# Three pairs of fields picked by one-hot matmuls in place of four, and another order of the first loads

### Which function is being tuned?

```python
e = jnp.stack([tbl_0[ids[:, 0]], ..., tbl_39[ids[:, 39]]], axis=1)   # 2048 x 40 x 64
p, q = e[:, rowidx], e[:, colidx]                                    # all 780 pairs i < j of fields
z = jnp.einsum('bie,fie,bif->bi', p, param, q)                       # param: 64 x 780 x 64
h = jnp.concatenate([z, dense_ctx], axis=1)                          # 2048 x 796
h = jnp.maximum(h @ W_top1 + b_top1, 0.0)                            # 512
h = jnp.maximum(h @ W_top2 + b_top2, 0.0)                            # 256
y = h @ W_top3                                                       # 1
```

### What was edited?

Pairs 0, 2 and 3 are picked, and pair 5 is gathered like the others. The first six pairs are asked for at given steps, pairs 1 and 3 go through the PSUM bank of z_ps, which the sums do not use before these pairs are copied. Table 1 is loaded ahead of the first weights, the identity after the id rows are converted, fewer warm matmuls run, and SyncE sends one weight load for each landing (two at one place).

```diff
-HOT_PAIRS = (0, 2, 3, 5)
-HOT_FIELDS = (1, 6, 7, 16, 19, 22, 24, 25)
+HOT_PAIRS = (0, 2, 3)
+HOT_FIELDS = (1, 6, 7, 16, 19, 22)
...
-HOT_AT = (0, 0, 1, 3)
-WARM_MATMULS = (9, 2)
+HOT_AT = (0, 0, 0)
+EARLY_AT = (0, 0, 0, 1, 2, 4)
+IN_Z = (1, 3)
+WARM_MATMULS = (4, 1)
...
-LOAD_AFTER = [(n, 2) for n in range(1, WHOLE) for _ in range(1 + (n % 2 == 0))]
-LOAD_AFTER += [(n, halves) for n in range(WHOLE, len(GATHER_PAIRS)) for halves in ((1, 2) if n < len(GATHER_PAIRS) - 2 else (2,))]
+LOAD_AFTER = [(n, 2) for n in range(1, WHOLE) for _ in range(1 + (n == 5))]
+LOAD_AFTER += [(n, halves) for n in range(WHOLE, len(GATHER_PAIRS)) for halves in (1, 2)]
...
 def pair_position(p):
-
+    if p < len(EARLY_AT):
+        return EARLY_AT[p]
...
+        def pair_bank(p):
+            return z_ps if p in IN_Z else x_ps
+
+        def bank_free(p):
+            return max((q + 1 for q in range(p) if (q in IN_Z) == (p in IN_Z)), default=0)
...
             load_hot(0)
+            load_hot(1)
+            wait_gathered(sp, 0, 2)
             load_w(0)
-            wait_gathered(sp, 0, 2)
-            load_hot(1)
             load_hot(2)
...
                 load_w(c)
-                if c == 1:
-                    load_hot(3)
...
-            act.dma_start(ident[:], identity).then_inc(ident_loaded, DMA)
-            act.dma_start(two[:], ones_two).then_inc(patterns_loaded, DMA)
             act.wait_ge(hot_ids_loaded, DMA)
             for o in range(len(HOT_PAIRS) - 1):
                 nc.scalar.activation(hot_ids_row[:, o, :], hot_ids_later[:, o, :], ACT.Copy).then_inc(hot_ids_float, 1)
+            act.dma_start(ident[:], identity).then_inc(ident_loaded, DMA)
+            act.dma_start(two[:], ones_two).then_inc(patterns_loaded, DMA)
...
-                if p > 0:
-                    pe.wait_ge(pair_copied, p)
+                if bank_free(p):
+                    pe.wait_ge(pair_copied, bank_free(p))
...
-                if j == 0:
-                    pe.wait_ge(hot_ids_ready, len(HOT_PAIRS) - 1)
+                if j < len(HOT_PAIRS) - 1:
+                    pe.wait_ge(hot_ids_ready, j + 1)
...
                 if r == 0:
                     pe.wait_ge(patterns_loaded, DMA)
+                    pe.wait_ge(pair_copied, max(IN_Z) + 1)
```

More of the change, by code:

```diff
@@ L348, in copy_pair @@
                 act.wait_ge(pair_transposed, p + 1)
-                nc.scalar.activation(fields(p), x_ps[:], ACT.Copy).then_inc(pair_copied, 1)
+                nc.scalar.activation(fields(p), pair_bank(p)[:], ACT.Copy).then_inc(pair_copied, 1)
             act.dma_start(hot_ids_later[:].rearrange("p o x -> p (o x)"), hot_ids).then_inc(hot_ids_loaded, DMA)
             act.dma_start(hot_rows_sb[:], hot_rows).then_inc(hot_rows_loaded, DMA)
-            act.dma_start(ident[:], identity).then_inc(ident_loaded, DMA)
-            act.dma_start(two[:], ones_two).then_inc(patterns_loaded, DMA)
             act.wait_ge(hot_ids_loaded, DMA)
@@ L447, in pick_pair @@
                     for f, rows in ((0, low), (1, high)):
-                        mm = nc.tensor.matmul(x_ps[rows, :], tab[:, o, f, k, :], hot[:, k, f, :],
+                        mm = nc.tensor.matmul(pair_bank(p)[rows, :], tab[:, o, f, k, :], hot[:, k, f, :],
                                               start=(k == 0), stop=(k == HOT_K - 1))
@@ L457, in transpose_pair @@
                     pe.wait_ge(gathered[i], (GATHER_PAIRS.index(p) + 1) * DMA)
-                if p > 0:
-                    pe.wait_ge(pair_copied, p)
+                if bank_free(p):
+                    pe.wait_ge(pair_copied, bank_free(p))
                 for b in range(BT):
-                    mm = nc.tensor.transpose(x_ps[:, b * P:b * P + P],
+                    mm = nc.tensor.transpose(pair_bank(p)[:, b * P:b * P + P],
                                              nat[:, p % NAT_SLOTS, b, :, :].rearrange("p f e -> p (f e)"), ident[:])
```

### Where does the old version spend its time?

The page is one execution under the profiler, slowest core; times in us unless marked ns, Lnnn a source line. Parts: engine busy times, 40 slices in busy tenths (PEclk is TensorE's granted clock), DMA queues, the critical chain, the costliest instruction groups (busy, mean ns, idle before and its releaser), DMA issues.

```text
span 200.5 us, 4196 instructions; the slowest of 8 cores (194.3 to 200.5 us)
## 1 busy us (share of the span) xinstructions
PE 192.3 (96%) x1844; PEld 129.2 (64%) x1844; DVE 134.3 (67%) x155; ACT 16.7 (8%) x38; POOL 63.0 (31%) x70
## 2 busy tenths in 40 slices
PE   7996598999999999999999999999999999999995
PEld 6553355666666667666676676666667677777782
DVE  0645724985697778797887878786887898880010
ACT  4401000000010000100000000000000000000011
POOL 4453754653564453455333445100000000000000
PEclk9969999999999999999999999999999999999999
DMA  5863765243464354456544444079100000000000
GB/s 70 248 151 93 223 199 116 61 147 101 123 186 144 69 198 119 124 142 184 150 114 125 118 121 122 16 225 319 42 0 3 2 0 3 0 3 0 0 0 0
DMA packets 7717, 20.35 MB, mean 102 GB/s; under 512 B 2434, under 2 KB 2579, under 8 KB 7572
## 3 DMA queue, kind: packets, MB, share of 16 engines
q1 hardware_dynamic: 5216, 17.89, 29.3%
q0 software_dynamic: 2048, 2.10, 6.0%
q10 hardware_dynamic: 436, 0.11, 0.3%
HBM read 20.09 MB, written 0.00 MB: 100 GB/s over the span
## 4 chain that ended last, share of the span: by engine, by line
PE 94%; another core or an unknown queue 3%; ACT 1%; issue 0%; POOL 0%; POOLq 0%
PE u L484 47%; PE z_ps L502 21%; PE x_ps L448 6%; PE u L514 6%; PE x_ps L462 4%; PE u L520 3%; PE z_ps L508 2%; PE u L559 2%; PE u L524 1%; ACT q_sb L349 1%; PE u L527 1%; PE u L565 1%; ACT h L372 0%; ACT y_row L374 0%
## 5 line engine op out<-in xcount | busy, mean ns | idle before, releaser
L416 DVE TENSOR_TENSOR prod<-u,q_sb 128x1024 f32<-128x1024 f32 x90 | 105.3, 1219 | 34.9 <-PE u L484 33.3
L484 PE MATMUL u<-q_sb,w_sb 64*128 64x256 f32 x800 | 99.4, 389 | 4.2 <-ACT q_sb L349 4.2
L484 PEld LDWEIGHTS u<-q_sb,w_sb 64*128 64x128 f32 x800 | 73.4, 186 | 26.8 <-issue 12.8
L326 POOL DMA_INDIRECT nat<-in_tbl,ids_sb x64 | 62.3, 974 | 63.8 <-DMA nat<-in_tbl,ids_sb 52.5
L502 PE MATMUL z_ps<-prod,two 128*32 128x256 f32 x720 | 46.6, 382 | 0.0
L502 PEld LDWEIGHTS z_ps<-prod,two 128*32 128x32 f32 x720 | 22.0, 109 | 18.9 <-issue 4.6
L349 ACT ACTIVATE q_sb<-x_ps 128x256 f32<-128x256 f32 x20 | 7.7, 385 | 109.1 <-PE x_ps L462 71.1
L448 PE MATMUL x_ps<-hot,tab 128*64 128x256 f32 x128 | 16.4, 414 | 0.1
L448 PEld LDWEIGHTS x_ps<-hot,tab 128*64 128x64 f32 x128 | 9.5, 147 | 6.6 <-issue 2.9
L396 DVE TENSOR_SCALAR hot<-hot_ids_sb,hot_rows_sb 128x512 f32<-128x512 f32 x24 | 10.8, 497 | 4.2 <-PE x_ps L448 3.2
L514 PE MATMUL u<-z_t,w_sb 128*128 128x256 f32 x56 | 12.6, 383 | 0.0
(11 more groups left out here) (23 smaller groups left out, 27.4 us busy)
## 6 DMA issues: line engine op xcount, KB each, us to landing
w_sb<-in_w_loads SPq DMA_DIRECT2D x25, 512.0 KB
tab<-in_hot_tables SPq DMA_DIRECT2D x4, 512.0 KB
w_sb<-in_w SPq DMA_DIRECT2D x1, 1792.0 KB, 10.6
nat<-in_tbl,ids_sb POOLq DMA_INDIRECT x64
w_sb<-in_w SPq DMA_DIRECT2D x1, 512.0 KB, 10.6
hot_ids_int<-in_first_ids SPq DMA_DIRECT2D x1, 256.0 KB
ident<-in_identity ACTq DMA_DIRECT2D x1, 64.0 KB
ids_sb<-in_ids SPq DMA_DIRECT2D x1, 40.0 KB, 1.9
```

The lines of the kernel that those rows point to most:

```text
L326: nc.gpsimd.indirect_dma_start(out=nat[:, p % NAT_SLOTS, b, f, :], out_offset=None, in_=tables[2 * p + f], in_offset=bass.IndirectOffsetOn ...
L416: nc.vector.tensor_tensor(prod[:, n % PROD_SLOTS, :, j - first, :, :].rearrange("p a h x -> p h a x"), u[:, s, :, :].rearrange("p h (a x) ...
L484: mm = nc.tensor.matmul(u[:, s, h, half * B:half * B + B], w_sb[rows, c % W_SLOTS, at, half, :], q_sb[rows, e // 2, e % 2, :], start=True, ...
```

### How fast was the old version?

| | us |
|---|---|
| time, median of 3 runs (205.08 to 205.86) | 205.49 |
| time of the profiled execution | 202.25 |
| its span, slowest core (core 5) | 200.5 |
| spans of cores 0 to 3 | 194.3 to 194.8 |
| TensorE busy (core 5) | 192.3 |
| VectorE busy | 134.3 |
| GpSimd busy | 63.0 |
| pick matmuls (L448), 4 pairs | 16.4 |
| transposes (L462), 16 pairs | 7.0 |

### What happened to the run time?

Run time went up by 1.1%.

The changed kernel took 206.06 us (median of 21 executions, 202.96 to 229.97), the kernel before 205.49 us in the same measurement (21 executions). The ratio is 1.0114, with a 95% interval of 1.0072 to 1.0156: slower by 1.1%, where 203.0 us had been forecast. The ratio compares executions in which no die was disturbed, so it is not the quotient of the two medians. The profiled execution took 204.73 us with a span of 202.9, against 202.25 and 200.5 before.

What follows compares the result with a forecast made beforehand. TensorE was taken to bound the kernel, nearly gap-free from about 38 us; 6 us won, 3.5 us lost waiting for gathered pairs, 2.5 us gained: 205.5 to 203.0 us, 8 times in 10 between 200.0 and 206.3.

Steps and rivals of the forecast that it cites:

- TensorE alone could come some 6 us earlier: Head: one pick, seven warm matmuls, one spread and copy waits removed, transposes added; TensorE some 6 us earlier.
- the seventh landing takes it back: Pair 9, now seventh gathered, lands later: core 5's gain capped at about 2.5 us, core 0 some 3 us later.
- one weight load per landing: Core 0's head: landings 2 to 3 us earlier, some 7 us apart instead of 8 to 9, pair 9 near 56.3.
- The step that failed was the last: All cores come to pace by the gathers at the head; slowest core, 200.5 us before, ends near 198.
- the gain of 2.5 us on one late core: Core 5, pair 9: landing at 55.92 us against transposes at 58.39 before; about 2.5 us, taken as the kernel's gain.
- The other side: Head: landings stay far apart, pair 9 waits until 58.8 us, granted clock falls; 207.0 us, chance of slower 0.19.

Runs made afterwards that it cites:

- the long warm-up: Changed kernel with nine and two warm matmuls again in place of four and one; first pick took 3.67 us, pair 9 came at 53.59 us on core 1.

### Why was the prediction wrong?

The main cause of the measured outcome: with pair 5 gathered, every later pair stands one place further back in GpSimd's line, and the program runs at the pace of that line until pair 9, the seventh pair to land. On the earlier die all that TensorE saved is spent waiting for landings. With the wait between gathers loosened, the cores of the die that ends earlier went from 196.9 to 187.9 us (the other die went from 201.6 to 220.1 us, so the kernel as a whole became slower); with the fourth pick put back and all else of the change kept, no gathered pair was waited for and the kernel measured 0.9984 times the time before (0.9890 to 1.0078); with the fourth pick taken from the old kernel and nothing else, it measured 1.0103 (0.9992 to 1.0214), beside 1.0082 (1.0024 to 1.0140) for the whole change on the same chip. These intervals overlap, and the medians over all executions of that set (204.67, 205.44 and 204.18 us, 204.77 before) do not order the kernels so. An earlier, shorter measurement, of the fourth pick put back and of the fourth pick taken from the old kernel, had ratios of 1.0132 and 0.9881, the other way round, although the executions behind the second took 202.83 to 205.22 us against 200.67 and 202.34 before; the spans of the cores agree in both. So the line of gathers explains why nothing was gained. The loss on top of that arises behind pair 9, on the die that ends later.

Point by point:

- That TensorE alone could come some 6 us earlier was right. With the gathers loosened, pair 9 was transposed at 46.4 to 48.8 us on the earlier die, against 53.3 to 53.8 us before. (The change takes away six of the eleven warm matmuls, not seven as was counted.)
- That the seventh landing takes it back was right, and its time nearly so: pair 9 was forecast near 56 us and came between 53.4 and 57.6 us on the eight cores. The earlier die was to end about 3 us later for it, at 197.3 us. Its median core ended at 196.9 us in the first set, but at 194.9 and 195.1 in two more sets of the same kernel, against 195.2 before.
- That one weight load per landing brings landings closer together was not borne out: three picks in the old order, with two loads at every second landing, had pairs 6.8 and 6.9 us apart, and the changed kernel 6.9. Pair 9's own landing, behind the one place with two loads, took 7.79 us in the changed kernel at the median of the cores.
- The step that failed was the last: "So all cores come to pace by the gathers at the head, and the slowest, 200.5 before, ends near 198." It took the gain of 2.5 us on one late core for a gain of the kernel, as if everything behind pair 9 took as long as before. It did not. On the die that ends later, which held the slowest core in every execution, pair 9 came at 53.4 to 55.9 us, no later than forecast, but the rest took 144.9 to 148.8 us, against 141.6 to 144.3 us on the later die before. The slowest core ended at 202.9 us.
- The other side was named in part: the granted clock did fall in the gaps. All eight cores ran for a spell at half clock between 33 and 73 us, where before none did behind 15 us. Such a spell ahead of pair 9 costs nothing, since the next wait takes it up; behind it, two cores of the earlier die lost 1.6 us each. With the waits filled by matmuls of zeros, 69% of the earlier die's cores kept the full clock, against 12% without. The 207 us named for this side lie near the measured 206.06, but by luck: the landings did not stay as far apart as feared, and the time was lost elsewhere.

The traces show where the time behind pair 9 goes on the later die. Without a loss this part takes 141.0 us; on cores 0 to 3 of the changed kernel it took 5.9, 7.3, 3.9 and 7.8 us more. TensorE stood idle there for 4.8, 4.3, 1.5 and 4.8 us, each time waiting for VectorE or ScalarE; a half-clock spell took 1.7 us on cores 1, 2 and 3; 0.7 to 1.3 us remain unexplained. On the later die before, TensorE idled for 2.7, 0, 0 and 0.4 us. The idle time goes with three picks: it is 0.8 us before (mean of the later die's cores in the profiled execution), 1.4 and 2.8 in two runs with the fourth pick put back, and 3.3 to 4.8 in the seven profiles of kernels that pick three and keep the gathers' waits, with the old order, the long warm-up and the filled waits too. So do the spans: over all executions the later die's median core ends at 199.1 us before, at 199.3 and 199.8 with four picks in the new order, and between 200.4 and 201.6 in the kernels of that last kind.

VectorE starts late on that die because results of TensorE reach it late, and this goes with the gathers. Between 14 and 64 us 17 products of the changed kernel began more than 0.6 us after all that they needed had ended by its record, all on the later die and each 1.0 to 1.7 us after the end of a gather, 16 of them the last of four; before there were 14, 0.6 to 1.5 us after one. No run changes the spacing of the gathers alone while keeping their waits, so that the gathers hold the results up is not shown, and why only one die does it is open.

### What carries over to other kernels?

Work taken off the busiest engine and given to a serial line of transfers lengthens that line for everything behind it: before the trade, set the time of each later landing, one place on, beside the time at which the faster engine will ask for it. A transfer line with a fixed pace takes up lost time ahead of its last binding landing and none behind it, so a core's lateness is only "absorbed" when it arises ahead of that point. And forecast the slowest core from its own die, behind the change as well as at it: a gain on one late core is no gain of the kernel.

### What was not expected of the hardware?

- With four gathers under way at once, one die ran 7 us faster than before and the other over 20 us slower, in all six executions: 187.9 against 220.1 us. On the slow one TensorE's instructions came one at a time, and for 20 us none is recorded on core 0; they went on towards the end of a 2.9 us pause of GpSimd, its longest since 24 us.
- In the profiled execution of the changed kernel, with idle waits of TensorE of 2.3 us at the most ahead of its transposes of pairs 5 to 9, every core had a spell at half clock, while the same kernel with those waits partly filled kept the full clock on most cores of its earlier die. With three picks in the old order and waits up to 2.7 us, 75 and 71% of that die's cores kept it too.
- On each of two chips the same die ended later in all but three of 107 executions, whichever kernel ran, by about 4 us at the median before.
